# Scores of a graph-attention step in two halves, on two banks of PSUM

## What was changed

The lookups of a step go to two banks of PSUM: those of visits 0 to 3 to `ps_l`, those of visits 4 to 7 to `ps_t`, where the turned source scores lay before; a semaphore is raised after each half. VectorE forms the scores of half 0, copies `fo`, builds quarter 2 of the next one-hot weights (which it built ahead of all scores before), copies the weights of half 0, makes `y` of visit 0, forms the scores of half 1, makes `y` of visit 1, and copies the weights of half 1. ScalarE takes the exponentials of half 0 ahead of visit 0, and those of half 1 after all that it does for visit 0. TensorE waits for all scores of the step before, before it turns the new source scores. No arithmetic is changed.

```diff
--- before.py
+++ after.py
@@ -691,6 +691,9 @@
         YV = CH - 1
         SN, S0, S1, S2 = 1, 1, 1 + HEADS * SV, 1 + 2 * HEADS * SV
 
+        HALF = SV // 2 * CH
+        looked = (ps_l[:, 0:HALF * 8], ps_t[:, 0:HALF * 8])
+
         def hv(t, at):
             return t[:, at:at + HEADS * SV].rearrange("p (h v) -> p h v", v=SV)
 
@@ -874,7 +877,7 @@
                 def body(q, i, n):
                     slot, need = ahead["step"]
                     act.wait_ge(at_d, ONE + n(CH))
-                    act.wait_ge(s1_d, ONE + n(1))
+                    act.wait_ge(s1_d, ONE + n(2))
                     for v in range(SV):
                         if v in (0, visits_in(n(1)) - 1):
                             for k in range(2):
@@ -882,7 +885,7 @@
                             settle(act, settled_act)
                         pick = act.copy(asrc[:, :, :, v], xg[:, bass.ds(slot[v], 1), :, RW:TW].rearrange("p o j h -> p (o j) h"))
                     pick.then_inc(as_d, 1)
-                    act.wait_ge(look_d, ONE + n(1))
+                    act.wait_ge(look_d, ONE + n(2))
                     for p in range(2):
                         turned(p, n)
 
@@ -908,12 +911,17 @@
                     act.activation(fo[:], zz[:, 3, :], ACT.Exp).then_inc(fo_d, 1)
                     if n(1) < NS - 1:
                         scaled(*following(q, i, n))
-                    act.wait_ge(s4_d, ONE + n(1) + 1)
-                    act.activation(w[:], sc[:].rearrange("p (c h) -> p c h", h=HEADS), ACT.Exp).then_inc(w_d, 1)
+                    def weights(half):
+                        at = slice(half * SV // 2 * CH, (half + 1) * SV // 2 * CH)
+                        act.wait_ge(s4_d, ONE + n(2) + half + 1)
+                        act.activation(w[:, at, :], sc[:].rearrange("p (c h) -> p c h", h=HEADS)[:, at, :], ACT.Exp).then_inc(w_d, 1)
+                    weights(0)
                     for v in range(visits_in(n(1))):
+                        if v == 1:
+                            weights(1)
                         if v >= 2:
                             widen(v, q, n)
-                        act.wait_ge(w_d, ONE + n(1) + 1)
+                        act.wait_ge(w_d, ONE + n(2) + v // (SV // 2) + 1)
                         act.wait_ge(py_d, ONE + seen(n(1)) + max(v - 1, 0))
                         for h in range(HEADS):
                             at = slice(h * HC, (h + 1) * HC)
@@ -1010,6 +1018,7 @@
 
                 def body(q, i, n):
                     pe.wait_ge(fmax_d, ONE + n(1))
+                    pe.wait_ge(s3_d, ONE + n(2))
                     pe.wait_ge(as_d, ONE + n(1) + 1)
                     for j in range(CH):
                         pe.transpose(ps_t[0:HEADS * SV, j * P:(j + 1) * P],
@@ -1051,16 +1060,18 @@
                         mix(early)
 
                     pe.wait_ge(pp_d, ONE + n(8) + 8)
-                    pe.wait_ge(s3_d, ONE + n(1))
+                    pe.wait_ge(s3_d, ONE + n(2))
                     for v in range(SV):
                         if v % 2 == 0:
                             pe.wait_ge(ht_d, ONE + n(SV // 2) + v // 2 + 1)
                         for j in range(CH):
                             c = v * CH + j
                             for k in range(3):
-                                mm = pe.matmul(ps_l[:, c * 8:c * 8 + 8], hot_t[:, v, j * P:(j + 1) * P], pair[:, k, :, v],
+                                at = looked[v // (SV // 2)][:, c % HALF * 8:c % HALF * 8 + 8]
+                                mm = pe.matmul(at, hot_t[:, v, j * P:(j + 1) * P], pair[:, k, :, v],
                                                start=(k == 0), stop=(k == 2))
-                    mm.then_inc(look_d, 1)
+                        if v % (SV // 2) == SV // 2 - 1:
+                            mm.then_inc(look_d, 1)
 
                     if keyed is not None:
                         pe.wait_ge(acc_d, ONE + seen(n(1)))
@@ -1213,7 +1224,7 @@
                     dve.tensor_tensor_scan(fmax[:], step_[:], ps_t[0:flat, :], -BIG, ALU.add, ALU.max).then_inc(fmax_d, 1)
 
                     dve.wait_ge(saved, ONE + n(1))
-                    dve.wait_ge(look_d, ONE + n(1))
+                    dve.wait_ge(look_d, ONE + n(2))
                     settle(dve, settled)
                     for v in range(SV):
                         dve.tensor_copy(st[:, S1:S1 + 2 * flat].rearrange("p (s v) -> p s v", v=SV)[:, :, v:v + 1],
@@ -1284,24 +1295,34 @@
                         build(1, *nxt)
                     if keyed is not None:
                         scales(keyed)
+                    scv = sc[:].rearrange("p (v j h) -> p v j h", j=CH, h=HEADS)
+                    dve.wait_ge(w_d, ONE + n(2))
+
+                    def scores(half):
+                        vs = slice(half * SV // 2, (half + 1) * SV // 2)
+                        one_half = sc[:, half * SV // 2 * CH * HEADS:(half + 1) * SV // 2 * CH * HEADS]
+                        lk = looked[half].rearrange("p (v j s) -> p v j s", j=CH, s=2 * HEADS)
+                        done = n(2) + half + 1
+                        dve.wait_ge(look_d, ONE + done)
+                        dve.tensor_tensor(scv[:, vs], asrc[:].rearrange("p j h v -> p v j h")[:, vs], lk[:, :, :, HEADS:2 * HEADS], ALU.add).then_inc(s1_d, 1)
+                        dve.wait_ge(s1_d, ONE + done)
+                        dve.scalar_tensor_tensor(one_half, one_half, SLOPE, one_half, ALU.mult, ALU.max).then_inc(s2_d, 1)
+                        dve.wait_ge(s2_d, ONE + done)
+                        dve.tensor_tensor(scv[:, vs], scv[:, vs], lk[:, :, :, 0:HEADS], ALU.subtract).then_inc(s3_d, 1)
+                        dve.wait_ge(s3_d, ONE + done)
+                        dve.tensor_scalar(one_half, one_half, 0.0, None, ALU.min).then_inc(s4_d, 1)
+
+                    def weights(half):
+                        at = slice(half * SV // 2 * CH, (half + 1) * SV // 2 * CH)
+                        dve.wait_ge(w_d, ONE + n(2) + half + 1)
+                        dve.tensor_copy(w_v[:, at, :], w[:, at, :]).then_inc(wv_d, 1)
+                        dve.wait_ge(wv_d, ONE + n(2) + half + 1)
+                    scores(0)
+                    dve.wait_ge(fo_d, ONE + n(1) + 1)
+                    dve.tensor_copy(fo_v, fo[:]).then_inc(fov_d, 1)
                     if n(1) < NS - 1:
                         build(2, *nxt)
-                    dve.wait_ge(look_d, ONE + n(1) + 1)
-                    lk = ps_l[:, 0:SV * CH * 2 * HEADS].rearrange("p (v j s) -> p v j s", j=CH, s=2 * HEADS)
-                    scv = sc[:].rearrange("p (v j h) -> p v j h", j=CH, h=HEADS)
-                    dve.wait_ge(w_d, ONE + n(1))
-                    dve.tensor_tensor(scv, asrc[:].rearrange("p j h v -> p v j h"), lk[:, :, :, HEADS:2 * HEADS], ALU.add).then_inc(s1_d, 1)
-                    dve.wait_ge(s1_d, ONE + n(1) + 1)
-                    dve.scalar_tensor_tensor(sc[:], sc[:], SLOPE, sc[:], ALU.mult, ALU.max).then_inc(s2_d, 1)
-                    dve.wait_ge(s2_d, ONE + n(1) + 1)
-                    dve.tensor_tensor(scv, scv, lk[:, :, :, 0:HEADS], ALU.subtract).then_inc(s3_d, 1)
-                    dve.wait_ge(s3_d, ONE + n(1) + 1)
-                    dve.tensor_scalar(sc[:], sc[:], 0.0, None, ALU.min).then_inc(s4_d, 1)
-                    dve.wait_ge(fo_d, ONE + n(1) + 1)
-                    dve.tensor_copy(fo_v, fo[:]).then_inc(fov_d, 1)
-                    dve.wait_ge(w_d, ONE + n(1) + 1)
-                    dve.tensor_copy(w_v, w[:]).then_inc(wv_d, 1)
-                    dve.wait_ge(wv_d, ONE + n(1) + 1)
+                    weights(0)
                     dve.wait_ge(fov_d, ONE + n(1) + 1)
                     last_visit = visits_in(n(1))
                     for v in range(last_visit + 1):
@@ -1310,6 +1331,10 @@
                             dve.tensor_tensor(y[v % 2][:, 0:YV].rearrange("p j (h c) -> p j h c", c=HC),
                                               xg[:, bass.ds(slot[v], 1), 0:YV, 0:RW].rearrange("p o j (h c) -> p (o j) h c", c=HC),
                                               bc(w_v[:, v * CH:v * CH + YV, :], 3, HC), ALU.mult).then_inc(y_d, 1)
+                        if v == 0:
+                            scores(1)
+                        if v == 1:
+                            weights(1)
                         if v == 1 and n(1) < NS - 1:
                             after = visits(following(q, i, n)[2])
                             build(3, *nxt)
```

## The computation

```python
def _gat_conv(x, edge_index, W, att_src, att_dst):      # xn = layernorm(x)
    src, dst = edges plus one loop per node
    xp = (x @ W).reshape(n, 4, 64)
    a_src = einsum('nhc,hc->nh', xp, att_src)
    a_dst = einsum('nhc,hc->nh', xp, att_dst)
    e = leaky_relu(a_src[src] + a_dst[dst], 0.2)
    e_max = segment_max(e, dst)
    e_exp = exp(e - e_max[dst])
    alpha = e_exp / segment_sum(e_exp, dst)[dst]
    return segment_sum(alpha * xp[src], dst)
x = x + relu(gat_conv(xn)) + mix(xn)                    # mix: q, k, v, then k2^T v and q2 kv
x = x + experts(layernorm(x))                           # sum over 8 experts of y_e * softmax_e
```

## Where the time went without the edit

| | before |
|---|---|
| time, median of 3 | 3111.72 us |
| the profiled execution's own time | 3108.58 us |
| its span in the trace | 3106.8 us |
| mean granted TensorE clock | 0.905 of full speed |
| PE busy (x instructions) | 2756.9 us, 89% (x18480) |
| DVE busy | 2402.4 us, 77% (x6528) |
| ACT busy | 1556.9 us, 50% (x4070) |
| POOL busy | 1492.1 us, 48% (x1580) |
| gathers, L765, POOL | x1564, mean 951 ns, from 81.1 us to 2072.7 us of the span |
| build of a quarter of the one-hot weights, L1178, DVE | x220, mean 1217 ns |
| last piece of the steps, the add into `acc`, DVE | ends at 2108.5 us |
| idle before VectorE's scan of the step that starts at 2015.41 us | 4.26 us, for the turned source scores |

### One profiled run, no edit

How to read it: one execution, slowest core, us unless ns; L and a number is a source line. 1 busy time by engine, 2 the same in 40 slices (tenths; PEclk the granted TensorE clock), 3 DMA queues, 4 the chain that set the end, 5 groups by cost and what they waited for, 6 DMA issues and landing times. The chain is left out here.

```text
span 3106.8 us, 61866 instructions
## 1 busy us (share of the span) xinstructions
PE 2756.9 (89%) x18480; PEld 2124.6 (68%) x18480; DVE 2402.4 (77%) x6528; ACT 1556.9 (50%) x4070; POOL 1492.1 (48%) x1580
## 2 busy tenths in 40 slices
PE   7787787888887999998988888888999999999999
PEld 6666666766676787787877777675566666666666
DVE  7476777778787777777878788786888888888865
ACT  3354555555555656565656556563343443434333
POOL 0777777777777777777777777750000000000000
PEclk9688887789888989899888888889999999999999
DMA  9544444444444555555544444444101101010000
GB/s 313 145 121 125 117 127 122 125 124 124 122 119 123 136 144 140 139 140 139 135 128 126 125 125 125 125 115 136 36 13 36 28 32 36 12 36 13 12 12 12
DMA packets 208688, 315.91 MB, mean 102 GB/s; under 512 B 84449, under 2 KB 142818, under 8 KB 208226
## 3 DMA queue, kind: packets, MB, share of 16 engines
q0 software_dynamic: 75360, 212.42, 26.2%
q1 hardware_dynamic: 125250, 92.39, 9.9%
q10 hardware_dynamic: 7744, 7.15, 0.7%
HBM read 279.46 MB, written 26.86 MB: 99 GB/s over the span
## 5 line engine op out<-in xcount | busy, mean ns | idle before, releaser
L765 POOL DMA_INDIRECT xg<-edge_table,idx x1564 | 1486.8, 951 | 511.2 <-issue 501.8
L1080 PE MATMUL ps_y<-y,hotw 128*128 128x260 f32 x3512 | 838.7, 398 | 27.1 <-issue 12.1
L1080 PEld LDWEIGHTS ps_y<-y,hotw 128*128 128x128 f32 x3512 | 672.9, 198 | 171.8 <-issue 35.9
L920 ACT ACTIVATE y<-xg,w 128x65 f32 x1756 | 464.9, 337 | 7.5 <-ACT w L912 0.4
L1310 DVE TENSOR_TENSOR y<-xg,ps_v 128x780 f32<-128x780 f32 x439 | 417.1, 960 | 9.2 <-DVE ps_v L1303 1.0
L985 ACT CAST hotw<-hot 128x512 f32<-128x512 bf16 x439 | 266.1, 621 | 226.1 <-PE ps_y L1080 222.5
L1659 PE MATMUL ps_ye<-wo,xg 128*128 128x256 f32 x1568 | 365.3, 379 | 0.6 <-DVE xg L1969 0.5
L1659 PEld LDWEIGHTS ps_ye<-wo,xg 128*128 128x128 f32 x1568 | 292.4, 190 | 98.3 <-issue 47.0
L872 ACT COPY hot_t<-ps_o 128x1024 bf16<-128x1024 bf16 x220 | 213.5, 1013 | 226.0 <-PE ps_o L1008 221.7
L1695 PE MATMUL ps_h<-tables,w 128*128 128x448 f32 x832 | 321.2, 539 | 0.0
L1762 ACT ACTIVATE tables<-tables,bnb,bns 128x448 f32<-128x448 f32 x208 | 156.5, 760 | 306.2 <-DVE tables L1980 306.2
(11 more groups left out here) (308 smaller groups left out, 3802.7 us busy)
## 6 DMA issues: line engine op xcount, KB each, us to landing
xg<-edge_table,idx POOLq DMA_INDIRECT x1564
mix_rows<-kk SPq DMA_DIRECT2D x49, 257.0 KB
xg<-mix_rows SPq DMA_DIRECT2D x7, 1799.0 KB, 8.2
xb<-in_xt SPq DMA_DIRECT2D x50, 128.0 KB
xnk<-in_x SPq DMA_DIRECT2D x50, 128.0 KB
x<-in_x SPq DMA_DIRECT2D x7, 896.0 KB, 12.4
xt<-in_xt SPq DMA_DIRECT2D x7, 896.0 KB, 13.3
xb<-in_xt SPq DMA_DIRECT2D x24, 256.0 KB
```

The source lines that it names most:

```text
L765: pool.indirect_dma_start(xg[:, q * OCT + u, j, :], None, dr["table"], bass.IndirectOffsetOnAxis(ap=idx[o % IDX][:, c:c + 1], axis=0)).the ...
L920: mul = act.activation(y[v % 2][:, YV, at], xg[:, bass.ds(slot[v], 1), YV, at].rearrange("p o c -> p (o c)"), ACT.Copy, scale=w[:, v * CH ...
L1080: mm = pe.matmul(ps_y[v % 2][:, 0:RW], hotw[v % 2][:, j, :], y[v % 2][:, j, :], start=(j == 0), stop=(j == CH - 1))
```

## Measured

About level: a run takes 0.19% more time than it did.

The changed kernel takes 3117.47 us (median of 26 runs, 3112.68 to 3124.68) against 3111.27 us of the kernel before in the same number of runs: a ratio of 1.0019, 95% interval 1.0013 to 1.0025, or 6.2 us more. One of the runs of the kernel before took 5921.82 us and stands outside the fast ones that are compared; its other 25 lie between 3107.54 and 3115.13 us. The profiled execution took 3115.38 us, with a span of 3113.6 us (before: 3106.8). VectorE is busy 2443.1 us instead of 2402.4 and has 6803 instructions instead of 6528; ScalarE is busy 1568.3 us instead of 1556.9.

A forecast was written before the change was run, and what follows sets the result against it. The prediction took gathers to bound the steps until about 2073 us, leaving only the end to cost: 1.1 + 2.9 + 0.4 = +4.4 us, 3116.1 us. It forecast 3116.0 us, range 3110.5 to 3119.5 us.

The forecast's parts named there:

- The steps are bound by the gathers, so a shorter chain gives nothing back: Steps until about 2073 us: GpSimd issues gathers back to back, never waiting for a slot, so halving scores and weights gains nothing.
- the strongest case for a gain: Late steps: VectorE's shorter wait for lookups and a last step hiding the table load give 2 us back, 3109.7 us.
- In the last step the second table load delays VectorE's first add by 2.9 us: Last step: exponentials reload their table after the square root, 1.28 us; first add at 98.0 instead of 95.07 us, +2.9 us.
- The later visits hand this on: Last step, later visits: paced by VectorE, they pass on the first add's delay of 2.9 us.
- Two steps without slack carry 0.55 us each, because VectorE waits for exponentials that stand behind the mixing branch's square on ScalarE: Steps near the end: one-hot weights start 0.75 us later, less 0.2 of later waiting; about 0.55 us each, +1.1 us together.
- The experts' first root needs its table again, +0.4 us: Experts, after the steps: the first square root must load its table again, perhaps +0.4 us.

## Looking back

### Why the prediction was right

The prediction was 3116.0 us, and 3117.5 was measured. The forecast change was +4.4 us and the measured one +6.2. The direction and the main cause were right; one term, TensorE's clock, was not in the sum, and one of the smaller terms had the right size for a cause that turned out minor.

**The main cause of the measured outcome** is the last of the 55 steps of the attention, each of which works 8 visits (a visit is a group of 512 edges with a block of 128 nodes). There ScalarE does the second half of the exponentials behind a square root, so it loads its table twice in a row (1.28 us each), and VectorE waits 3.80 us for the weights. The first scaling of `acc` comes 2.8 us later, and TensorE, idle for 3.51 us meanwhile, works its next 16 products with half the clock granted at first, in 6.24 us; in the old kernel they took 4.45 us from the first start to the last end. The step grows from 31.11 to 35.73 us. Putting the exponentials ahead of the root in that step alone brought it to 32.17 us and the time to 1.0005 of the kernel before (0.9996 to 1.0015); splitting only the exponentials and the copy of the weights, in the last step of the old kernel alone, made that step 34.60 us long and the time 1.0013 (1.0004 to 1.0022). The whole change gives 1.0019 (1.0013 to 1.0025). The intervals overlap in part, so the proof is the length of the step in the traces, and the times agree with it.

**"The steps are bound by the gathers, so a shorter chain gives nothing back": held.** GpSimd issues a gather every 1.25 us from 81.1 us on, but for 13 pauses that both kernels have; the last one left at 2071.73 us before and at 2072.83 us after, a difference that is smaller than that between two traces of changed kernels (2071.3 and 2077.0). Its gaps behind `y`, the scaled rows whose products free a slot for gathers, stay at 0.3 us. 275 more instructions on VectorE in those steps cost nothing that can be seen: the change of order on ScalarE in one step took the ratio from 1.0019 to 1.0003 (0.9994 to 1.0012) with all of them still in place. The halves work as meant: the first `y` of the last step starts 10.58 us after the scan and not 12.18, but TensorE starts that visit's products at 13.42 us and not 13.38, being busy with the mixing branch. So the strongest case for a gain, a shorter wait for the lookups and a last step that hides the table load, for 2 us back, did not come about.

**"In the last step the second table load delays VectorE's first add by 2.9 us": held, 2.84 measured** (the first scaling of `acc`, 20.52 us after the scan and not 17.68). The load is the cause, and not the wait for the mixing branch's square: with the exponentials behind the square but ahead of the root, the first scaling came 17.77 us after the scan, as in the old kernel (17.68). The Trainium skill, page "ScalarE: Activation LUTs", section "What ACT_TABLE_LOAD costs", gives 1283 ns for the load and 1380 ns more for a drain at every switch. The 1.28 us are in this trace. The drain is not: the root starts at 2094.46 us and takes 0.21, the load starts at 2094.69 and the exponentials at 2095.99, so a switch costs 1.3 us here.

**"The later visits hand this on": they added to it.** From the first scaling to the end of the last add there are 13.4 us in the old kernel and 15.2 in the changed one. The prediction let the later visits pass on the 2.9 us unchanged. The missing 1.8 us are TensorE's clock, which it did not ask about. With 8 products of constants in the idle stretch of the changed kernel the granted clock stayed at 1.00, the 16 products took 1.99 us for each 8, and the step was 1.8 us shorter (33.93 us), though TensorE had more to do. The page "TensorE: Matmul & The Clock Gate" of the Trainium skill, section "Part 1: The HAM clock gate", says that the clock follows how busy the engine has been lately; the trace agrees, with 0.50 granted from 2101.4 to 2104.5 us behind the idle stretch.

**"Two steps without slack carry 0.55 us each, because VectorE waits for exponentials that stand behind the mixing branch's square on ScalarE": the size held, the cause for the most part did not.** The two steps ahead of the last one are 1.05 us longer in the profiled execution, and VectorE begins its one-hot weights 0.57 us later after the scan (14.51 and not 13.94). But with the exponentials ahead of the square in every step it still began them at 14.38 us, and that step took 31.38 us, not 31.51 and not the old 30.88. So the order on ScalarE is worth 0.13 us of the 0.57. The rest is VectorE's own new order, as the traces read and no run tested: the second half of the scores stands between the first two scalings, so that the second one ends at 14.22 us after the scan and not 14.01, and a second copy of weights (0.22 us) follows it. That the sum came to 1.1 us all the same was luck. It was also too small for most traces: the sum of these two steps is 61.7 and 62.0 us in the two traces with the old order and 63.0, 63.0, 64.5, 64.6, 64.9 and 65.5 in the six with the new one, so 1.0 to 3.8 us. Most of the part above 1 is the clock again: VectorE comes later to `y` of visit 2, TensorE waits for 0.8 to 2.05 us where it did not wait before, and in four of the twelve such steps it works the next 16 products in 5.43 us and not in 3.75, with 0.50 granted for a part of them.

**"The experts' first root needs its table again, +0.4 us": fell.** The load is there (2115.11 us, 1.28 us long), but ScalarE was idle then and for 4.85 us after it. The part behind the steps is 0.5 us longer all the same, 998.8 against 998.3; it lies between 998.5 and 999.0 in five of the other runs, with one table load or two, and at 1000.8 in the sixth, so the load is not the cause of these 0.5 us, and what is stays open.

The sum of 1.1 + 2.9 + 0.4 = 4.4 us was 1.8 smaller than the 6.2 between the medians, about as much as the clock cost in the last step. The two profiled executions are 6.8 us apart, and there the sum reads 1.7 + 4.6 + 0.5 = 6.8, where 0.66 of the 1.7 was there before the two steps ahead of the last one began, a part for which no cause is shown. The figure of 3116.0 also rests on 3111.72 us for the old kernel, 0.45 above its median of 26 runs.

What stays open: whether the loss in the two steps ahead of the last one could be had back by another place for the second half of the scores or for the one-hot weights on VectorE; no run moved them.

### What to carry to other kernels

Where the profile shows an engine that issues without a pause (here the gathers, every 1.25 us for 1990 us, with a few short pauses), a shorter chain beside it gains nothing, and the change is to be judged by the stretch behind it, in which nothing hides a delay. When an activation is split or moved, look for what lies between the two parts in the program of that engine, above all a function of another table, in every variant of a step and the last one too. And count what a wait does to TensorE behind it: here idle stretches of 1.9 to 2.3 us were followed by a lower clock about every second time, and longer ones each time, and it cost another 0.7 to 1.8 us in the last step.

### What the runs showed of the hardware

- TensorE's products (16 in a row, for two visits) took 3.75 us behind short idle stretches and 5.15 to 6.24 us behind long ones, with 0.50 granted at the worst (1.2 of 2.4 GHz). In the eight traces together no such stretch of up to 1.87 us was followed by slow products, and every one above 2.23 us was. Of 49 stretches of 1.89 to 2.30 us 27 were and 22 were not: the run with the exponentials ahead of the root has 3.75 us behind 2.23 us and 5.43 us behind 1.89. So the length of the stretch alone does not decide it. Filling a stretch with useless products kept TensorE at full speed and made the step 1.8 us (8 products) and 1.15 us (4 products) shorter.
- The lower clock comes in steps without such a stretch too. In both kernels half the clock is granted while TensorE makes the lookups and the mixing branch's products, ahead of the first `y`: 0.52 on average from 2085.4 to 2092.2 us before, 0.51 from 2087.0 to 2093.0 us after.
- A load of ScalarE's table took 1.28 us with no drain beside it, and delayed nothing where it fell into idle time (at 2115.11 us; when it was done ScalarE still waited 4.85 us for the input of its root).
- The stream of 1564 gathers has 13 places where two follow each other by 3.3 to 4.4 us and not by 1.25, one about every 142 us, in each of the eight traces; no wait on another engine ends them.
